# Latent product in plain fp32 on 64x64 quarters, with a rotation of unsplit queries and a DMA reorder

**Profiler page.** One profiled execution on the slowest core, in us unless ns is written; L12 is line 12 of the kernel. 1 busy time (PEld: TensorE's weight loads), 2 busy tenths in 40 slices (PEclk: granted clock), 3 DMA queues, 4 the chain that ended last, 5 costly groups with the idle time before them and its releaser, 6 DMA issues.

```text
span 464.4 us, 10338 instructions
## 1 busy us (share of the span) xinstructions
PE 427.2 (92%) x3537; PEld 405.2 (87%) x3537; DVE 387.7 (83%) x756; ACT 245.4 (53%) x860; POOL 318.4 (69%) x296
## 2 busy tenths in 40 slices
PE   4899869995999999999999999999999999998785
PEld 4798659895999999999999999899999999997684
DVE  3799998798598899899988999889988998885643
ACT  2345636832297237842686149614882378526613
POOL 1257967775388669884888488857887598764424
PEclk9999989999799999999999999999999999999989
DMA  8991110002000002000200020000100010001000
GB/s 303 359 259 37 46 35 25 0 1 59 2 1 1 3 11 68 0 0 0 79 0 0 0 78 1 0 0 24 55 0 0 13 45 1 2 2 45 1 25 23
DMA packets 21722, 18.64 MB, mean 40 GB/s; under 512 B 7936, under 2 KB 21184, under 8 KB 21568
## 3 DMA queue, kind: packets, MB, share of 16 engines
q1 hardware_dynamic: 20832, 17.90, 12.2%
q10 hardware_dynamic: 864, 0.40, 0.5%
HBM read 16.19 MB, written 2.10 MB: 39 GB/s over the span
## 4 chain that ended last, share of the span: by engine, by line
PE 75%; DVE 13%; ACT 6%; issue 3%; DMA 1%; POOL 0%; SPq 0%; POOLq 0%; DVEq 0%
PE q_ps L1110 25%; PE lat_ps L1126 13%; PE bank L1189 10%; PE bank L1217 7%; PE bank L1152 5%; PE bank L1229 4%; PE bank L1180 3%; PE bank L1165 3%; ACT prob L541 3%; DVE qt L309 2%; PE bank L1054 1%; DVE qsin L770 1%; ACT prob_t L551 1%; PE bank L1197 1%; DVE qsin L782 1%
## 5 line engine op out<-in xcount | busy, mean ns | idle before, releaser
L418 POOL TENSOR_TENSOR qcos<-qcos,qsin 128x512 f32<-128x512 f32 x96 | 127.4, 1327 | 60.9 <-DVE qsin L782 38.8
L1110 PE MATMUL q_ps<-xt,a_w 128*128 128x256 f32 x1152 | 158.5, 287 | 9.2 <-issue 4.0
L1110 PEld LDWEIGHTS q_ps<-xt,a_w 128*128 128x128 f32 x1152 | 144.8, 191 | 11.5 <-issue 7.1
L309 POOL TENSOR_TENSOR qt<-qcos,qt 128x512 fp32r<-128x512 f32 x64 | 82.6, 1290 | 25.4 <-ACT qt L522 25.0
L1126 PE MATMUL lat_ps<-qt,m_w 128*128 128x256 f32 x576 | 82.1, 288 | 2.1 <-issue 2.1
L1126 PEld LDWEIGHTS lat_ps<-qt,m_w 128*128 128x128 f32 x576 | 74.3, 193 | 2.6 <-issue 2.6
L541 ACT ACTIVATE prob<-bank,rowmax 128x64 f32<-128x64 f32 x240 | 71.9, 346 | 3.4 <-DVE rowmax L821 3.4
L522 ACT ACTIVATE qt<-qcos 128x512 fp32r<-128x512 f32 x64 | 40.5, 633 | 53.0 <-POOL qcos L418 52.4
L526 ACT ACTIVATE latent<-lat_ps 128x256 f32<-128x256 f32 x64 | 25.4, 397 | 77.4 <-PE lat_ps L1126 77.3
L541 ACT ACTIVATION_READ_ACCUMULATOR prob<-bank,rowmax 128x1 f32 x240 | 57.0, 240 | 0.0
L309 DVE TENSOR_TENSOR qt<-qcos,qt 128x512 fp32r<-128x512 f32 x32 | 52.9, 1654 | 1.1
(11 more groups left out here) (107 smaller groups left out, 610.9 us busy)
## 6 DMA issues: line engine op xcount, KB each, us to landing
xn<-in_x SPq DMA_DIRECT2D x8, 256.0 KB, 3.0
wq_in<-in_wq SPq DMA_DIRECT2D x8, 256.0 KB, 7.2
wq_in<-in_wo_t SPq DMA_DIRECT2D x4, 512.0 KB, 4.3
xres<-in_x SPq DMA_DIRECT2D x8, 256.0 KB, 2.9
out_y<-y SPq DMA_DIRECT2D x16, 128.0 KB, 1.8
wkcq_in<-in_w_kc_q SPq DMA_DIRECT2D x8, 192.0 KB, 7.1
wqr_in<-in_w_qr_t SPq DMA_DIRECT2D x1, 1536.0 KB, 9.2
gu_in<-in_gate_up_t SPq DMA_DIRECT2D x1, 1408.0 KB, 9.7
```

What stands on the lines that cost most here:

```text
L309: eng.tensor_tensor(qt[:, n % QC, LO, :], qcos[:, n % 2, :], qt[:, n % QC, HI, :].bitcast(F32), ALU.subtract).then_inc(qt_ready[n % QC], 1)
L418: pool.tensor_tensor(qcos[:, n % 2, :], qcos[:, n % 2, :], qsin[:, n % 2, :], ALU.add).then_inc(q_summed, 1)
L1110: mm = pe.matmul(q_ps[n % 2][:, half * TILE:(half + 1) * TILE], a_w[:, ws, k, at:at + P], xt[:, xs, k, :], start=(i == 0), stop=(i == len( ...
```

**Starting point.**

- time, median of 3 (range): 466.38 us (464.8 to 467.15)
- profiled execution: own time, span: 466.2 us, 464.4 us
- mean granted TensorE clock: 0.984
- TensorE matmul busy: 427.2 us (92%)
- VectorE busy: 387.7 us (83%)
- ScalarE busy: 245.4 us (53%)
- GpSimd busy: 318.4 us (69%)
- chain that ended last: PE 75%, DVE 13%, ACT 6%, issue 3%, DMA 1%

**Computes.**

```python
B, S, DIM = 32, 64, 256;  H, K, DC, DCQ, R = 16, 128, 64, 192, 64;  HID = 704
...
q_hk = (hidden_q @ Wq.T).reshape(Bv, Sv, H, K)
q_big = jnp.einsum('bshk,hkq->bshq', q_hk, w_kc_q)
q_big = _apply_rope(q_big, sin_q, cos_q)            # x*cos + rotate_half(x)*sin
kv_r = _apply_rope(kv_c, sin_k, cos_k)
q_r = jnp.einsum('bshq,hqr->bhsr', q_big, W_qr)
k_r = jnp.einsum('bld,hdr->bhlr', kv_r, W_kr)
scores = jnp.einsum('bhsr,bhlr->bhsl', q_r, k_r)
attn = softmax(scores)
ctx_c = jnp.einsum('bhsl,bld->bhsd', attn, kv_r)
ctx_lat = jnp.einsum('bhsd,hkd->bhsk', ctx_c, w_kc_kv)
return ctx_lat.transpose(0, 2, 1, 3).reshape(Bv, Sv, H * K) @ Wo.T
...
x = x + xattn(layernorm(x), ctx_512, ...)
x = x + ffn(layernorm(x), ...)   # gate/up 256->704, silu, down 704->256; integer weights minus 128, times a scale
```

**Change tried.** The latent product of a group (two pairs, four heads) is now twelve plain fp32 matmuls, each of one head's 64x64 block of M at its own quarter of the array (rows by head, columns by pair), in three rounds of four, into two PSUM banks. One of the two is a bank of the query units, so `q_unit` of n = 1, 5, 8 and 11 waits for ScalarE's copy of the latent. M is not split, and the rotated queries aren't either: the copies of the high part and the subtractions for the low part are gone. The columns of A are laid out so that a dimension and its rotation partner stand in the two halves of one unit at the same partition, so `rope` is two 128x512 multiplications for every unit. For the unit of the short blocks (kind 0) eight DMAs of 32 partitions each bring the rotated result to the partitions of its head; SyncE issues them, 32 a tile. Folding A goes in 12 steps of 512 columns instead of 16 of 384, folding M in three steps of 64x64 matmuls without zeros; the subtraction of the zero point from the feed-forward weights moves from VectorE to ScalarE; the branch's two sides change places and the flag is read at unit 8 of tile 1.

```diff
 
 
-        a_w = sb("a_w", [P, 2, KX, PAIRS * QW], F32R)
-        m_w = sb("m_w", [P, 2, PAIRS, QC, P], F32R)
+        a_w = sb("a_w", [P, 2, KX, GROUPS, QC, 2, P], F32R)
+        m_w = sb("m_w", [P, QC, PAIRS, DC])
 
 
         early = ExitStack()
-        wqr_in = early.enter_context(nc.sbuf_tensor("wqr_in", [P, PAIRS, QW], F32))
-        wkr_in = early.enter_context(nc.sbuf_tensor("wkr_in", [P, PAIRS, P], F32))
+        wqr_in = early.enter_context(nc.sbuf_tensor("wqr_in", [P, PAIRS, DCQ], F32))
+        wkr_in = early.enter_context(nc.sbuf_tensor("wkr_in", [P, PAIRS, DC], F32))
...
-        qcos = sb("qcos", [P, 2, UW])
         qsin = sb("qsin", [P, 2, UW])
-        qt = sb("qt", [P, QC, 2, UW], F32R)
+        q_mixed = sb("q_mixed", [P, 2, TILE])
+        q_short = sb("q_short", [P, 2, 2, TILE])
+        q_long = sb("q_long", [P, 2, 2, 2, TILE])
...
-        q_ps = [psum(f"q_ps{n}") for n in range(2)]
-        lat_ps = psum("lat_ps")
+        q_lat = psum("q_lat", 3 * 512)
+        q_ps = [q_lat[:, 0:512], q_lat[:, 2 * 512:3 * 512]]
+        lat_ps = q_lat[:, 512:2 * 512]
 
...
+        def rotated(n):
+
+            g, kind = n // QC, n % QC
+            return q_mixed[:] if kind == 0 else q_long[:, g % 2, kind - 1]
+
+        def lat_banks(g):
+
+            at = 0 if g == 1 else 512
+            return q_lat[:, at:at + 2 * 512].rearrange("p (e c) -> p e c", e=2)[:, :, 0:TILE]
...
+            def move_short(t, g):
+
+                sp.wait_ge(q_summed, UNITS * t + QC * g + 1)
+                for p in range(2):
+                    for e in range(2):
+                        for a in range(2):
+                            src, dst = DC * p + RB * e, DC * e + RB * a
+                            sp.dma_start(q_short[dst:dst + RB, g % 2, p, :],
+                                         q_mixed[src:src + RB, a, :]).then_inc(q_moved, 16)
...
+                if queries:
+                    move_short(t, 0)
...
+                    for g in range(1, GROUPS):
+                        if peeled(t, 0):
+                            load_wo(g)
+                        move_short(t, g)
                 if ending:
                     for s in range(SUBS):
...
                 pool.wait_ge(q_read, UNITS * t + n + 1)
-                pool.tensor_tensor(qcos[:, n % 2, :], qcos[:, n % 2, :], qsin[:, n % 2, :],
-                                   ALU.add).then_inc(q_summed, 1)
-
-            def low_queries(t, n):
-
-                if n % QC:
-                    pool.wait_ge(qt_hi[n % QC], UNITS // QC * t + n // QC + 1)
-                    split_queries(pool, n)
+                q = rotated(n).rearrange("p c n -> p (c n)")
...
-            def copy_queries(t, n):
-                g, kind = n // QC, n % QC
-                if kind == 0:
-                    return
-                act.wait_ge(q_summed, UNITS * t + n + 1)
-                if n >= QC or not peeled(t, 0):
-
-                    act.wait_ge(lat_done, PAIRS * t + 2 * g + kind - 2)
-                act.activation(qt[:, kind, HI, :], qcos[:, n % 2, :], ACT.Copy).then_inc(qt_hi[kind], 1)
-
-            def copy_latent(t, p):
-                act.wait_ge(lat_done, PAIRS * t + p + 1)
-                act.activation(latent[:, :, p, :], lat_ps[:, 0:TILE].rearrange("p (b i) -> p b i", b=TB),
+            def copy_latent(t, g):
+                act.wait_ge(lat_done, GROUPS * t + g + 1)
+                act.activation(latent[:, :, 2 * g:2 * g + 2, :].rearrange("p b e i -> p e b i"),
+                               lat_banks(g).rearrange("p e (b i) -> p e b i", b=TB),
                                ACT.Copy).then_inc(lat_ready, 1)
...
-            def high_m(p):
-                act.wait_ge(m_folded, p + 1)
-                act.activation(m_w[:, HI, p, :, :], m_bank[:, 0:QW].rearrange("p (c d) -> p c d", c=QC),
-                               ACT.Copy).then_inc(m_hi, 1)
+            def high_a(step):
+                act.wait_ge(a_folded, step + 1)
+                act.activation(a_part(step, HI), a_bank[step % QC][:].rearrange("p (k n) -> p k n", k=2),
+                               ACT.Copy).then_inc(a_hi, 1)
+
+            def copy_m(c):
+                act.wait_ge(m_folded, c + 1)
+                act.activation(m_w[:, c], m_bank[:].rearrange("p (n d) -> p n d", d=DC),
+                               ACT.Copy).then_inc(m_ready, 1)
...
+                    act.wait_ge(ffn_loaded, 48)
+                act.activation(src.bitcast(F32), src, ACT.Copy, bias=-ZERO_POINT).then_inc(w_centred, 1)
                 act.wait_ge(w_centred, i + 1)
-                src, w = ffn_parts[i]
...
+                g, kind = n // QC, n % QC
                 dve.wait_ge(q_ready, UNITS * t + n + 1)
-
-                if n >= 2:
-                    dve.wait_ge(*units_ready(t, n - 2))
...
-                if n % QC == 0:
...
-
-                    dve.tensor_tensor(by_position(qcos[:, n % 2, :]), by_position(q_ps[n % 2][:]),
-                                      table(ropeq[:, 0, QC - 1, :]), ALU.mult)
-                    for mine, other in ((slice(0, P // 2), slice(P // 2, P)), (slice(P // 2, P), slice(0, P // 2))):
-                        last = dve.tensor_tensor(by_position(qsin[mine, n % 2, :]), by_position(q_ps[n % 2][other, :]),
-                                                 table(ropeq[mine, 1, QC - 1, :]), ALU.mult)
-                else:
...
-                                      table(ropeq[:, 0, 0:2, :]), ALU.mult)
-                    last = dve.tensor_tensor(by_chunk(qsin[:, n % 2, :]), by_chunk(q_ps[n % 2][:])[:, ::-1],
-                                             table(ropeq[:, 1, 0:2, :]), ALU.mult)
-                last.then_inc(q_read, 1)
-
-            def high_low_queries(t, n):
-
-                g, kind = n // QC, n % QC
-                dve.wait_ge(q_summed, UNITS * t + n + 1)
-                if g or not peeled(t, 0):
-                    dve.wait_ge(lat_done, PAIRS * t + 2 * g)
-                dve.tensor_copy(qt[:, kind, HI, :], qcos[:, n % 2, :]).then_inc(qt_hi[kind], 1)
-                dve.wait_ge(qt_hi[kind], UNITS // QC * t + g + 1)
-                split_queries(dve, n)
+                if n >= 2 or not peeled(t, 0):
+                    dve.wait_ge(q_summed, UNITS * t + n - 1)
+                if kind == 0 and (g or not peeled(t, 0)):
+                    dve.wait_ge(q_moved, 16 * MOVES * GROUPS * t + 16 * MOVES * g)
+                if g >= 2 or not peeled(t, 0):
+                    dve.wait_ge(lat_done, GROUPS * t + g - 1)
+
+                def by_position(a):
+                    return a.rearrange("p c (b i) -> p c b i", i=S)
+
+                def table(fn):
+                    return ropeq[:, fn, min(kind, 1)].unsqueeze(2).broadcast_to([P, 2, TB, S])
+
+                q = by_position(q_ps[n % 2].rearrange("p (c n) -> p c n", c=2))
+                dve.tensor_tensor(by_position(rotated(n)), q, table(0), ALU.mult)
+                dve.tensor_tensor(by_position(qsin[:, n % 2, :].rearrange("p (c n) -> p c n", c=2)), q[:, ::-1],
+                                  table(1), ALU.mult).then_inc(q_read, 1)
 
...
+                dve.wait_ge(a_hi, step + 1)
+                dve.tensor_tensor(a_part(step, LO), a_bank[step % QC][:].rearrange("p (k n) -> p k n", k=2),
+                                  a_part(step, HI).bitcast(F32), ALU.subtract).then_inc(a_split, 1)
...
-            def centre_ffn(i):
-
-                src = ffn_parts[i][0]
-                if i == 0:
-                    dve.wait_ge(ffn_loaded, 48)
-                dve.tensor_scalar(src.bitcast(F32), src, ZERO_POINT, None, ALU.subtract).then_inc(w_centred, 1)
...
+            def fold_a(step, pairs=(0, 1)):
+                g, kind = step // QC, step % QC
+                if step >= QC:
+                    pe.wait_ge(a_split, step - QC + 1)
+                for p in pairs:
+                    pe.wait_ge(wq_loaded[2 * g + p], 32)
                     for e in range(2):
-                        h = 2 * p + e
-                        mm = pe.matmul(a_bank[k][:, e * DCQ:(e + 1) * DCQ], wq_in[:, h, k * P:(k + 1) * P],
-                                       wkcq_in[:, h, :], start=True, stop=True)
+                        h = 4 * g + 2 * p + e
+                        if kind == 0:
+                            for k in range(KX):
+                                out = a_bank[0][:, k * TILE:(k + 1) * TILE].rearrange("p (a n) -> p a n", a=2)
+                                mm = pe.matmul(out[:, :, (2 * p + e) * RB:(2 * p + e + 1) * RB],
+                                               wq_in[:, h, k * P:(k + 1) * P],
+                                               wkcq_in[:, h, 2 * DC:DCQ].rearrange("p (a r) -> p a r", a=2),
+                                               start=True, stop=True)
+                        else:
+                            k = kind - 1
+                            out = a_bank[kind][:, p * TILE:(p + 1) * TILE].rearrange("p (c n) -> p c n", c=2)
```

(124 more changed lines are left out.)

119 lines of the change are left out of this document (36 added, 83 removed).

**Effect.** New time over old: 0.9706, so faster.

The kernel after takes 452.23 us (median of 4, 451.51 to 453.39) against 466.06 us before in the same comparison: a ratio of 0.9706, 95% interval 0.9673 to 0.9739, about 13.8 us. The profiled execution took 453.39 us, its span is 451.5 us.

What follows compares the result with a forecast made beforehand. The prediction took TensorE as the limit in the loop and VectorE in the first tiles. Savings of 18 - 6 + 7 + 2 - 1 = 20 us gave 446 us, range 436 to 457 us.

Steps and rivals of the forecast that it cites:

- The latent product: In the loop on TensorE: twelve plain fp32 matmuls take 1.55 us against 2.12, saving 0.57 us a group, about 18 us.
- The new wait for the bank: TensorE waits before unit 8 for ScalarE's copy: some 0.8 us a tile, costing 6 us over eight tiles.
- VectorE and the folding at the start: First tiles: VectorE loses subtractions, second sine pass and centring, saving 7 us; the fold's smaller matmuls give back about 1.
- The small DMAs at the start: No term in the sum; only a slower case: eight in series, 14.4 us a group against 12.5, about 530 us.
- The branch: Entry to the loop: the earlier flag and swapped branch save perhaps 2 us.
- The relief of VectorE in the loop is worth nothing: In the loop: relieving VectorE, GpSimd and ScalarE gains nothing, since TensorE hardly waits for them.

**Why the forecast was right on the whole and wrong in several steps.**

The forecast was 446 us, 20 us less; the kernel takes 452.23 us against 466.06, 13.8 us less, in the stated range and in the stated direction.

**The main cause.** TensorE is the limit in the loop, and the new latent product takes less of its time: a tile of the loop takes 48.66 us instead of 49.57. Over four tiles that is 3.6 us, and with the tile behind the branch and the ending some 5.8 us (an estimate from the stretches of the two traces). The swapped sides of the branch are worth 4.0 us: alone in the kernel before they took it from 464.98 to 460.99 us, and put back in the kernel after they took it from 452.23 to 456.25 us. Beside the branch a wait of 2.0 us for VectorE's layer norm went as well. The first two tiles would have gained another 7.4 us, but the reorder by DMA, eight small transfers a group, takes that back: without the small DMAs (and the values that they carry) the kernel took 444.6 us, so they cost 7.6 us, all of it at the start.

**The latent product, forecast at 0.57 us a group and 18 us in all: mis-sized.** The price of a group's twelve 64x64 matmuls was taken from eight such matmuls in attend, 1.55 us, and they take 1.46. What the form saves in its own line is even 0.73 us a group (8.78 us a tile before, 5.83 after without the wait; sums of starts to next starts over one tile of each timeline). But its neighbours pay. A query unit in front of plain fp32 work takes 1.50 us to the next start (248.88 to 250.38), in front of fp32r work 1.43 (244.61 to 246.04). Over a tile query units went from 17.6 to 18.1 us, gate and up from 5.87 to 6.35, the transpositions of the probabilities from 1.47 to 1.65, the down projection from 3.52 to 3.61. That is 1.3 us a tile that the sum left out; that the change of format is its cause was not tried by itself. With the wait of 0.79 us, 2.95 - 0.79 - 1.3 leaves 0.9, which is what the tile of the loop gained. The Trainium skill, in "TensorE: Matmul & The Clock Gate", section "Part 3: Packing small matmuls", says that small matmuls at different positions of the array run at the same time; by that rule this trace agrees, with 24 records of 384 and 409 ns on average in 1.46 us.

**The new wait for the bank, forecast at 0.8 us a tile: right in its size, not in its places.** Unit 8 needs a bank that ScalarE must first copy out. The wait measured 0.72 to 0.81 us of idle time, once in each of tiles 2 to 7. The forecast took it that at the other latent products a feed-forward piece stands between; in tile 1 there is no feed-forward yet and the wait comes three times, in tile 0 it does not show. So the total, 6.8 us over nine times, is near the 6 us forecast partly by chance.

**VectorE and the folding at the start, forecast at 7 us less 1: hidden in the result.** Tiles 0 and 1 together gained 0.1 us (108.35 to 108.24). Without the small DMAs they gained 7.4 us (100.95). That is the net of everything else that changed there. That VectorE's load counts there is shown: with 2.2 us of extra VectorE work a group tile 1 took 51.25 us instead of 45.22. How the 7.4 us divide is not; the folding, forecast to cost 1 us, takes some 2.5 us more of TensorE's time at full clock (an estimate from starts to next starts: A 8 x 1.30 before, 4 x 1.71 and 8 x 0.95 after; M 8 x 0.59 and 3 x 1.08).

**The small DMAs at the start, put at nothing: the step that failed.** The forecast looked at them only for their rate, eight of them in a quarter of a tile, and there it judged well: they are issued 0.6 us apart and land in 1.9 us, and in the loop TensorE never waits for them. It did not ask what stands ahead of them in SyncE's queue in tile 0: an issue that hung for 8.68 us while the weights loaded. The same issue took 7.70 us (from 19.37 us) in the trace of the kernel before. TensorE then stood still for 6.40 us ahead of the first latent product, and behind it the clock was granted at 0.50 (35.8 to 40 us). This missing term, 7.6 us, is the largest part of the gap between forecast and result.

**The branch, forecast at 2 us: mis-sized, 4.0 us.** The gap of 3.97 us was in the trace before, and the forecast took half of it without saying why. Swapped, it is 0.36 us in the kernel before and 0.18 us in the kernel after. Behind the gap comes the clock, granted at 0.53 from 117 to 122 us, near the lower of the two levels (1.2 GHz): the first query unit took 2.72 us from start to start and the latent product 1.86, where 1.43 and 1.06 are usual. The 2.0 us of waiting for VectorE's second layer norm, which went in the same stretch, were in no term.

**"The relief of VectorE in the loop is worth nothing": wrong as a statement on the new kernel.** With 2.2 us of extra VectorE work a group the kernel took 472.0 us, and a tile of the loop 50.45 us, more than the 49.57 before the change, with TensorE waiting 14.5 us for the copy of the latent instead of 6.8. Before the change the latent had a bank of its own. Now the next query unit needs ScalarE's copy, and ScalarE's order hangs on VectorE. The new form is only as good as the other engines are free.

That the total came within 6 us of the forecast is partly luck. The latent product with its wait gave about 7 us where 12 were forecast (an estimate, 0.91 us for each of eight tiles), and the start 0.1 where 6 were; the branch with 4.0 us for 2 and the layer norm with 2.0 for nothing made up a part.

What stays open: how much of the 7.6 us a better place for the first small DMAs would return, since with the first eight issued by ScalarE they landed 4 us earlier but the kernel still took 452.4 us, ScalarE's copies of the folded weights being late instead; and why the ending runs at different clocks in kernels that are the same there.

**What to carry to other kernels.**

When work moves from an engine to DMAs, look at the first use as well as at the rate: what stands ahead of them in the queue that issues them, at the time when the big loads run. When two users come to share a PSUM bank, an engine that had slack gets on the path, so idle time elsewhere is part of the price of the change. And put the side of a branch that usually runs first: two lines gave 4.0 us of 13.8.

**What the runs showed of the hardware.**

- A taken jump over the other copy of the loop left TensorE idle for 3.7 to 4.0 us; with the sides swapped the gap was 0.2 to 0.4 us. Whether the time goes into fetching the far code was not tried. The Trainium skill's "Advanced Engine Details and Errata", section "Control Flow Timing", gives about 108 ns for a compare and branch; the measured gap behind this jump is far above it, and the measurement decides.
- The eight small DMAs of a group take SyncE 5.0 us to issue, and each lands 1.9 us after its issue; while the big loads ran it took 5.0 to 6.8 us (issued by ScalarE from 18.95 us on). The Trainium skill's "DMA: Bandwidth & Descriptors", section "Issuing engines are not separate DMA queues", calls the time saved by issuing from several engines usually small beside the DMA itself; here one issue of 0.6 us is a third of a landing, but eight in a row take longer than the landing, and from ScalarE they took 6.09 us of its time.
- The same ending ran (clock from 400 to 430 us, then to the end) at a granted clock of 1.00 and 0.96 in 97.1 us with the branch put back, at 0.94 and 0.92 in 100.3 us in the kernel after, and at 0.89 and 0.86 in 102.5 us with the flag read late. So 5 us between profiled executions of such kernels can lie there, and stretches are safer to compare than totals.
